# Transposing the row maxima into a bank of the scores and taking the values 12 slots behind their first head

## The edit

The transposed maxima go to a bank of the scores by query (`s1[3]`, for the last group `s1[1]`) in place of the second half of `mix`. ScalarE copies them one slot earlier in its own order, behind the first exponential of the slot and not the second. The scores by query which write that bank next (slots 4k+2) wait for the copy. The values come in slot 4g+12 in place of 4g+14, so in the slots that also hold a transpose of maxima, and behind it; they no longer wait for `max_row`, and the maxima no longer wait for the strips' copies. The loop has 42 slots in place of 44.

```diff
-VALUES_AFTER = 14
+VALUES_AFTER = 12
...
+        max_bank = [s1[3][:, 0]] * (GROUPS - 1) + [s1[1][:, 0]]
...
-        SLOTS = HEADS - G + VALUES_AFTER + 2
+        SLOTS = HEADS + LAG + 2
...
-                act.activation(max_row[g % 2][:], mix[:, 1], ACT.Copy).then_inc(sm["max_row_ready"], 1)
+                act.activation(max_row[g % 2][:], max_bank[g], ACT.Copy).then_inc(sm["max_row_ready"], 1)
...
                 for g in range(GROUPS):
-                    if n == max_slot(g) + 1:
+                    if n == max_slot(g):
                         evacuate_max(g)
                     if n == values_slot(g) + 1:
                         evacuate_strip(g)
...
                     pe.wait_ge(sm["s1_reduced"], i // 2 - 1)
+                if i >= 6 and i // 2 % 2:
+                    pe.wait_ge(sm["max_row_ready"], (i // 2 - 1) // 2)
...
             def transpose_max(g):
                 pe.wait_ge(sm["s1_reduced"], 2 * g + 2)
-                if g == 0:
-                    pe.wait_ge(sm["flag_ready"], 1)
-                elif g >= 3:
-                    pe.wait_ge(sm["strips_ready"], g - 2)
-                for t in range(T):
-                    last = pe.transpose(mix[:, 1, t * P:(t + 1) * P], neg_max[:, g, t], ident[:])
+                for t in range(T):
+                    last = pe.transpose(max_bank[g][:, t * P:(t + 1) * P], neg_max[:, g, t], ident[:])
...
             def values(g):
                 b, h = divmod(G * g, H)
                 pe.wait_ge(sm["probs_ready"], G * g + G)
-                pe.wait_ge(sm["max_row_ready"], min(g + 3, GROUPS))
                 if g == 0:
+                    pe.wait_ge(sm["flag_ready"], 1)
                     pe.wait_ge(sm["ones_ready"], 1 + B)
...
             def transpose_strips(n):
...
-                if n >= 2:
+                if n == 1:
+                    pe.wait_ge(sm["max_row_ready"], GROUPS)
+                elif n >= 2:
                     pe.wait_ge(sm["attn_ready"], T * min(n, 3))
...
                     for g in range(GROUPS):
                         if n == max_slot(g):
                             transpose_max(g)
+                    for g in range(GROUPS):
                         if n == values_slot(g):
                             values(g)
```

## What the kernel has to compute

```python
# x, ctx: (16, 256, 256) f32; 16 heads of 16; mask all ones in the inputs drawn
q, k, v = proj(layernorm(x), Wq, bq), proj(ctx, Wk, bk), proj(ctx, Wv, bv)
scores = einsum('bhqd,bhkd->bhqk', q, k) / sqrt(16)
scores = where(mask == 0, -1e9, scores)
attn = softmax(scores)                       # the maximum of each row is subtracted
out = einsum('bhqk,bhkd->bhqd', attn, v)     # "the values"
x = x + tanh(g_xattn) * (merge_heads(out) @ Wo.T + bo)
x = x + tanh(g_ffn) * ffn(layernorm(x), rhs) # both operands rounded to int8, scaled back
```

## The kernel as it stood

| | us |
|---|---|
| time before, median of 3 runs | 74.81 (74.55 to 77.55) |
| the profiled execution: its own time | 74.65 |
| the profiled execution: span of its slowest core | 72.9 |
| PE busy | 60.9 (84%) |
| DVE busy | 41.6 (57%) |
| ACT busy | 34.7 (48%) |
| one score reduction, DVE L506, x16 | 1.222 each |
| one exponential, ACT L370, x32 | 0.598 each |

### Its profile

The page is one execution under the profiler, slowest core; times in us unless marked ns, Lnnn a source line. Parts: engine busy times, 40 slices in busy tenths (PEclk is TensorE's granted clock), DMA queues, the critical chain, the costliest instruction groups (busy, mean ns, idle before and its releaser), DMA issues.

```text
span 72.9 us, 1392 instructions; the slowest of 8 cores (70.5 to 72.9 us)
## 1 busy us (share of the span) xinstructions
PE 60.9 (84%) x502; PEld 43.8 (60%) x502; DVE 41.6 (57%) x92; ACT 34.7 (48%) x77; POOL 29.4 (40%) x56
## 2 busy tenths in 40 slices
PE   5996899605999999789999999999989997998600
PEld 5995778304855866456566565758658553876200
DVE  0064077981506629998485869860611249959850
ACT  3310135310004240979696969692988444424400
POOL 5932009881000000580200004999998008454900
PEclk9999999985557999999999999999999999999985
DMA  0967998997775005554300000000000000000044
GB/s 8 271 151 250 306 291 298 339 372 204 254 254 180 1 0 188 191 197 87 129 4 9 0 0 4 0 0 9 0 0 0 0 0 0 9 0 4 0 151 155
DMA packets 6489, 7.86 MB, mean 108 GB/s; under 512 B 912, under 2 KB 4880, under 8 KB 6480
## 3 DMA queue, kind: packets, MB, share of 16 engines
q1 hardware_dynamic: 5904, 6.82, 29.6%
q0 software_dynamic: 288, 0.79, 2.9%
q10 hardware_dynamic: 288, 0.14, 0.6%
HBM read 3.02 MB, written 0.52 MB: 49 GB/s over the span
## 4 chain that ended last, share of the span: by engine, by line
PE 59%; DMA 12%; DVE 9%; ACT 6%; POOL 4%; issue 4%; SPq 1%; DVEq 1%; ACTq 0%
PE mix L774 10%; PE s L717 9%; DMA ctx_in<-in_ctx_t 8%; PE s L659 8%; PE s L740 7%; PE s L633 5%; PE s L745 5%; DMA q_stack<-q_lo 4%; PE s L817 4%; POOL k_stack L225 3%; PE mix L761 3%; ACT probs L370 2%; DVE amax L542 2%; DVE neg_max L506 2%; PE s L829 2%
## 5 line engine op out<-in xcount | busy, mean ns | idle before, releaser
L506 DVE TENSOR_REDUCE neg_max<-s 128x4 f32<-128x1024 f32 x16 | 19.4, 1222 | 8.2 <-PE s L717 8.0
L370 ACT ACTIVATE probs<-s 128x512 f32<-128x512 f32 x32 | 17.6, 598 | 7.5 <-PE s L745 7.1
L717 PE MATMUL s<-k_stack,q_stack 64*128 64x256 f32 x64 | 8.6, 350 | 3.3 <-DMA q_stack<-q_lo 3.3
L717 PEld LDWEIGHTS s<-k_stack,q_stack 64*128 64x128 f32 x64 | 5.2, 200 | 7.6 <-issue 7.1
L774 PE MATMUL mix<-probs,v_ones 128*32 128x256 f32 x112 | 7.5, 384 | 0.9 <-ACT probs L370 0.5
L740 PE MATMUL s<-max_row,pick 64*128 64x512 f32 x32 | 7.5, 464 | 0.7 <-ACT v_ones L375 0.4
L666 PE MATMUL s<-const-bfloat16-1.0 128*128 128x128 bf16 x72 | 6.7, 278 | 0.8 <-PEq L941 0.8
L666 PEld LDWEIGHTS s<-const-bfloat16-1.0 128*128 128x128 bf16 x72 | 6.5, 130 | 0.8 <-issue 0.7
L745 PEld LDWEIGHTS s<-q_stack,k_stack 64*128 64x128 f32 x64 | 6.1, 186 | 0.7
L745 PE MATMUL s<-q_stack,k_stack 64*128 64x256 f32 x64 | 6.4, 276 | 0.0
L299 POOL TENSOR_SCALAR rhs_round<-rhs_in,rhs_amax 128x256 f32<-128x256 f32 x2 | 0.9, 478 | 13.1 <-DVE rhs_amax L501 13.1
(11 more groups left out here) (105 smaller groups left out, 98.2 us busy)
## 6 DMA issues: line engine op xcount, KB each, us to landing
q_stack<-q_hi SPq DMA_DIRECT2D x7, 128.0 KB, 2.1
q_stack<-q_lo SPq DMA_DIRECT2D x7, 128.0 KB, 2.1
k_stack<-k_hi SPq DMA_DIRECT2D x6, 128.0 KB, 2.7
k_stack<-k_lo SPq DMA_DIRECT2D x6, 128.0 KB, 2.8
x_in<-in_x SPq DMA_DIRECT2D x2, 256.0 KB, 5.6
ctx_in<-in_ctx_t SPq DMA_DIRECT2D x2, 256.0 KB, 6.8
mask_in<-in_mask SPq DMA_DIRECT2D x2, 256.0 KB, 6.9
out<-res SPq DMA_DIRECT2D x3, 128.0 KB, 2.3
```

The source lines that it names most:

```text
L370: act.activation(probs[:, i % PROBS], s2[i % S2_BANKS][:], ACT.Exp, scale=SCALE).then_inc(sm["probs_ready"], 1)
L506: dve.tensor_reduce(neg_max[:, g, :, c:P:HALF].rearrange("p t j -> p j t"), s1_pairs[m % 2][:], AXX, ALU.max, negate=True).then_inc(sm["s1 ...
L717: last = pe.matmul(s1[(i + j) % S1_BANKS][:, qt], qs[b][rows, f, c, qt * P:(qt + 1) * P], ks[b][rows, f, c], start=True, stop=not masked)
```

## A guess before measuring

TensorE was taken to bound the kernel from the first head to the output projection. Removed waits (-0.4, -0.5 us) and opened gaps (+0.4, +0.6, +0.4 us) summed to +0.5 us, giving 75.3 us, range 74.5 to 76.1.

## On the chip

The kernel now needs 3.3% more time.

The change made the kernel slower: 76.97 us (median of 4 runs, 76.81 to 77.21) beside 74.68 us for the kernel before on the same chip (median of 4 runs, 74.49 to 77.55), a ratio of 1.033 with a 95% interval of 1.028 to 1.038. The run of 77.55 us fell in a slower state of the chip, and the ratios compare fast runs alone. The likeliest case was given as 75.3 us, with a range that ended at 76.1.

The account below looks back on a forecast made before the run.

Parts of the forecast that it names:

- the wait of the values for the copied maxima: Steady cycles: values no longer wait for the copied maxima, some 0.08 us in each of five cycles, -0.4 us.
- the new wait of the scores by query: Steady cycles: scores by query now wait for the copied maxima, covered by the values that stand between; no cost.
- The gap before the rhs transposes: After the last scores by query: rhs transposes wait for one more reduction, no longer hidden by the values, +0.6 us.
- a delay of +0.4 us: Near the start: the maxima's copy goes ahead of v's copy on ScalarE, delaying scores by key, +0.4 us.
- a wait of 0.53 us: At the end: values of group 5 no longer idle for the last copy of maxima, -0.5 us.
- 0.4 us that the normalisation opens: At the end: only a pair of scores, 0.7 us, covers the normalisations before the transposes of attn, +0.4 us.
- The rival that the delays would merge: Rhs and normalisation gaps lie within the removed 0.53 us wait, start's shift absorbed: 74.0 us; no separate chance given.

## Looking back

### Why the prediction was wrong

The main cause of the 2.3 us: the change keeps TensorE's work (60.9 us busy in both kernels) and takes away the spacing of its order. The values, about 1 us of TensorE work, stood between one pair of scores by key and the next, and hid most of the exponential, which has to read a bank of PSUM (the memory that TensorE writes to) before the next pair may write it. Moved behind the maxima, they left only a step of scores by query in that interval. TensorE then idles 0.55 us in every cycle of four heads, five times in all, and a cycle took 3.79 us where it took 3.47. (It grew by less than 0.55 us because the kernel before lost some 0.3 us a cycle in small waits.) Two runs show it. With the values cut in two and one half put back between the pairs, maxima and all waits left as changed, the idle time vanished and the cycle took 3.53 us. With exponentials of half length in the changed kernel, 0.38 for 0.60 us, the idle time fell by the same 0.22 us, to 0.33. The maxima's new bank has a share in it: with the values put back to their old place and only that bank changed, the kernel took 77.57 us, as the scores by query then waited 0.69 us in each cycle for the copied maxima. The new bank needs the values in front of the scores by query, and the exponential needs them where they were.

Point by point:

- In the steady cycles the prediction saw only a gap that closes, the wait of the values for the copied maxima, -0.4 us over five cycles, and held the new wait of the scores by query to be covered by the values. Both are right: no idle stands before either, and the wait that went was nearer 0.16 us a cycle than the 0.08 forecast, as the step from the scores by key to the values took 0.48 us before and 0.32 us in a run in which nothing waited. This is still the step that failed. The waits of the new order were not followed through to the scores by key, which need an exponential and had lost the work between them. In place of -0.4 us the cycles gave +1.14 us over the four of them from head 4 to head 20.
- The gap before the rhs transposes was forecast, by the right mechanism: the values had run already when the last reduction was waited for. It was put at +0.6 us, and the idle time measured 0.94 us; the stretch from head 20 to the rhs transposes grew by 0.82 us. The term took 0.7 us for the scores by key that stand in between. They ended only 0.46 us behind the last scores by query (50.23 beside 49.77), and so covered less of the reduction.
- At the start a delay of +0.4 us was forecast, because the copy of the maxima goes ahead of the copy of v on ScalarE. The scores by key of head 4 came 0.29 us later. The copy did stand on the path, but the one that waited was the next step of scores by query, 0.69 us, whose bank now holds the maxima. And the copy, a row of 0.38 us, held the copy of v up by 0.27 us alone (starts at 29.63 and 29.90), since the rows of ScalarE overlap.
- At the end the prediction set a wait of 0.53 us that goes against 0.4 us that the normalisation opens. The stretch from the rhs transposes to the output projection became 0.18 us shorter; -0.1 was the balance forecast. Both parts are in the trace: the 0.53 us is gone, and the transposes of the normalised values took 0.97 us for 0.66, with the second normalisation ending 0.04 us before their last two.
- The rival that the delays would merge and leave 74.0 us did not come about: the delay at the start, the one before the rhs transposes and the one of the normalisation are each in the trace.

The prediction also held that TensorE bounds the kernel before, with small gaps alone. With exponentials of half the columns in the kernel before, and TensorE's work unchanged, its cycle fell from 3.47 to 3.17 us and its time from 75.00 to 72.55 us, so ScalarE was on the path already, for 0.3 us a cycle. The section Identifying the Most-Contended Engine of the Trainium skill's page "Perfetto Trace Analysis" calls matmul busy time a poor measure of how near a kernel is to roofline, as matmuls are pipelined. The traces agree that it is a poor measure: the kernel before shows 19.89 us busy in the 21 us from 28.0 to 49.0, and yet lost 1.9 us of nearly that stretch (from the scores by key of head 0 to the rhs transposes) when the exponential became shorter.

Two things stay open. The values were cut in two for five groups (76.32 us, beside 75.00 for the kernel before on that chip) and for four (76.47 us); these times lie 0.4 to 0.5 us further from the kernel before than their traces do over the stretch from the first scores by key to the output projection, and the intervals of their ratios reach from 1.005 to 1.030. Part of it lies ahead of that stretch: with four groups cut, the first scores by key started at 28.94 us, beside 28.51 in the kernel before. So what the cycles cost in the time is known through the trace, to some tenths. And the earlier place of the values with the maxima left in their old bank was not run, so what that place costs by itself is not shown.

### What to carry to other kernels

When steps change places in the order of an engine that is said to be full, list for each step what it waits for, and the work that stands between the two ends of that wait, in the old order and in the new. Here two waits needed TensorE work beside them, 0.76 us from scores by key through the exponential to the next scores by key, and the one through the copy of the maxima; one block of 1 us hid only one of the two until it was cut. A shorter version of the other engine's step, in the kernel before, is a cheap test of how much is hidden already: here distances between starts showed it and idle times did not.

### What the runs showed of the hardware that was not expected

- One long wait at the start came with a loss greater than itself. With the copy of the maxima one slot later TensorE stood still for 1.67 us, until 29.93, after a stretch of dense matmuls (2.20 of 2.20 us busy from 26.0 to 28.2). The granted clock then read 0.50, the 1.2 GHz level, from 31.5 to 41.3 us; the values took 1.90 us for 1.07, two cycles took 6.07 and 5.35 us where later ones took 4.03, and the clock was back at 1.00, the 2.4 GHz level, behind that. On the other seven cores it read 0.68 to 0.90 over that stretch. Waits of 0.69 us at the same place (the changed kernel), and again in each cycle (the maxima's bank changed alone), left it at 1.00 on all cores from 28 to 58 us. That the longer wait caused the fall is inferred from this comparison.
- A TensorE row without idle time before it can hide a loss of some 0.1 us. In the kernel before the scores by key read 0.50 us long, with exponentials of half length 0.40, and only the distance from start to start, set beside that run, shows the loss. The length alone does not prove a wait: in that same run the scores by key behind the rhs transposes, with the exponentials ahead of them done at 46.86, read 0.50 us too (at 48.12).
